# Two transformer layers with top-1 and top-2 experts: no stage of its own between the first attention and the first experts, and no normalized rows in DRAM

### What is the reference?

```python
def _L0_attn_ref(x, Wq, bq, Wk, bk, Wv, bv, Wo, bo):        # 16 heads of 8
    Q, K, V = [(x @ W.T + b).reshape(B, S, H, dk) for W, b in ((Wq, bq), (Wk, bk), (Wv, bv))]
    scores = jnp.einsum('bqhd,bkhd->hbqk', Q, K)
    attn = jax.nn.softmax(scores, axis=1)
    return jnp.einsum('hbqk,bkhd->bqhd', attn, V).reshape(B, S, dm) @ Wo.T + bo

def _L0_ffn_ref(x, gate_w, gate_b, w1, b1, w2, b2):          # 8 experts, top 1
    top1 = jnp.argmax(xf @ gate_w.T + gate_b, axis=-1)
    for e in range(n_experts):
        y = jax.nn.relu(xf @ w1[e].T + b1[e]) @ w2[e].T + b2[e]
        out = out + jnp.where((top1 == e)[:, None], y, 0)

xn = _layernorm(x)
x = x + _L0_attn_ref(xn, ...) + _L0_ffn_ref(xn, ...)
xn = _layernorm(x)
x = x + _L1_attn_ref(xn, ...) + _L1_ffn_ref(xn, ...)
```

### What was edited?

- The first block stores no normalized rows. It keeps scale and shift of all rows (`rs0`, `sh0`) in SBUF. In the attention the tile `xr` is loaded from x, and ScalarE normalizes it and writes the destination numbers after unit 1 of each head.
- The third block is gone. The small loads go out on ScalarE's queue at the start of the attention; GpSimd writes the spare rows and makes the masks there too. The weights of the first experts are loaded during the last head, into the SBUF of the q and k slot that this head does not use. The tables are made by VectorE behind the last sums, and the padding rows are written by GpSimd behind the last scatter, both in the attention's block.
- The first experts load on ScalarE's queue, ahead of their first copy, the whole of x and of the attention's output (4 MB each), which the fifth block had loaded by tiles, and the shared expert's weights.
- In the fifth block scratch tiles lie in the first experts' weights, and only the experts' output is loaded by tiles.

```diff
-                def store_norm(t, q):
-                    sp.wait_ge(a_xn, t + 1)
-                    settle(sp, settled)
-                    sp.dma_start(xn0_d[:, bass.ds(t * SUB, SUB), :], xn[:, q, :, :]).then_inc(a_xnd[q], 16)
...
-                    act.copy(xn[:, q, :, D:DR].bitcast(U32), dest0[:, bass.ds(t * SUB, SUB)].unsqueeze(2))
...
-            qk = sb("qk", [KROWS, 2, 2, T], BF16, ph)
+            qk0 = w0[0:KROWS, :, :, :].rearrange("p a e h -> p (a e h)").bitcast(BF16)\
+                .rearrange("p (a t) -> p a t", a=2)
+            qk1 = sb("qk1", [KROWS, 2, T], BF16, ph)
+            qk = [qk0, qk1]
...
-                    sp.dma_start(xr[:, s, :, :], xn0_d[:, bass.ds(h * SUB, SUB), :]).then_inc(b_xr[s], 16)
+                    sp.dma_start(xr[:, s, :, 0:D], x[:, bass.ds(h * SUB, SUB), :]).then_inc(b_xr[s], 16)
...
+                    if is_last(h, H):
+                        sp.wait_ge(b_s2, 32 * (H - 1))
+                        settle(sp, settled)
+                        sp.dma_start(w0[:, 0, :, :], w1_0).then_inc(c_w0, 16)
+                        sp.dma_start(w0[:, 1, :, :].rearrange("p e (c d) -> p e c d", c=HC), w2_0).then_inc(c_w0, 16)
...
                 inverse(last, 3)
+                dve.wait_ge(b_norm, 4 * H - 3)
+                for part in table_parts(dve):
+                    part()
+                dve.wait_ge(c_s, 16 * SMALL)
+                dve.tensor_tensor(b2x[:], b2x[:], bo_bc[:].unsqueeze(1).broadcast_to([P, E, D]), ALU.add)
...
                         if j == 1:
                             if started(h, 2):
                                 act.wait_ge(b_sc[s], 32 * (h - s))
+                            act.wait_ge(b_xr[s], 8 * (h - s) + 16)
+                            for n in range(SUB):
+                                act.activation(xr[:, s, n, 0:D], xr[:, s, n, 0:D], ACT.Identity,
+                                               bias=sh0[:, h, n:n + 1], scale=rs0[:, h, n:n + 1])
+                            act.copy(xr[:, s, :, D:DR].bitcast(U32), dest0[:, h * SUB:(h + 1) * SUB].unsqueeze(2))
                             act.copy(idx[:, s, :], row0[:, bass.ds(h * SUB, SUB)]).then_inc(b_idx, 1)
...
+                act.dma_start(b2x[:], b2_0.partition_broadcast(P)).then_inc(c_s, 16)
+                act.dma_start(bo_bc[:], bo.partition_broadcast(P)).then_inc(c_s, 16)
+                act.dma_start(wqkv[:], W_qkv).then_inc(c_s, 16)
...
                 act.wait_ge(b_qk[0][0], LOADS)
                 store_v(act, VPART * len(V_AT))
...
+                pad_fill(pool)
+                link = chain(pool, c_m, 0)
+                link(pool.memset(mdiag[:], 1.0))
...
                 sweep(H, body)
+                pad_rows(pool)
                 for s in range(2):
                     pool.wait_ge(b_sc[s], 16 * SUB * NT // 2)
+                pads_written(pool)
...
+                    if layer == 0:
+                        half = TT // 2
+                        for u in range(2):
+                            act.dma_start(oT[:, :, u * half:(u + 1) * half],
+                                          oT_p[:, u, :].rearrange("d (t r) -> d t r", t=NT)).then_inc(c_x, 16)
+                        x2_v = x2[:].rearrange("p (t u b) d -> p u t (b d)", t=NT, u=2)
+                        for u in range(2):
+                            act.dma_start(x2_v[:, u, :, :],
+                                          x_p[:, u, :, :].rearrange("p (t b) d -> p t (b d)", t=NT)).then_inc(c_x, 16)
+                        act.dma_start(ws[:, 0, :], sh_w1).then_inc(c_ws, 16)
+                        act.dma_start(ws[:, 1, :].rearrange("p (c d) -> p c d", c=HC), sh_w2).then_inc(c_ws, 16)
...
-                    sp.dma_start(oT[:, q, :].rearrange("p (u r) -> p u r", u=2),
-                                 oT_p[:, :, bass.ds(t * 2 * P, 2 * P)]).then_inc(d_x[q], 16)
                     sp.dma_start(ye[:, q, :, :].rearrange("p (u b) d -> p u b d", u=2),
                                  y0_v[:, :, bass.ds(t * 2, 2), :]).then_inc(d_x[q], 16)
-                    sp.dma_start(rows_of(t).rearrange("p (u b) d -> p u b d", u=2),
-                                 x_p[:, :, bass.ds(t * 2, 2), :]).then_inc(d_x[q], 16)
```

More of the change, by code:

```diff
@@ L170, in layer_kernel @@
         bs1 = sb("bs1", [P, NB1], I32)
+        w0 = sb("w0", [P, 2, E, HID])
+        bo_bc = sb("bo_bc", [P, D])
+        b1c = sb("b1c", [P, E * HC])
+        b2x = sb("b2x", [P, E, D])
+        wqkv = sb("wqkv", [P, 3 * D])
+        bqk1 = sb("bqk1", [P, 2])
+        bv1 = sb("bv1", [P, D])
+        lnw = sb("lnw", [P, D])
+        lnb = sb("lnb", [P, D])
+        mdiag = sb("mdiag", [P, P])
+        mcross = sb("mcross", [P, P])
+        c_w0 = sem("c_w0")
+        c_w1 = sem("c_w1")
+        c_ws = sem("c_ws")
+        c_x = sem("c_x")
+        c_s = sem("c_s")
+        c_m = sem("c_m")
+        SMALL = 9
+        rs0 = sb("rs0", [P, NT, SUB])
+        sh0 = sb("sh0", [P, NT, SUB])
         vstack = ExitStack()
@@ L208, in layer_kernel @@
             a_xT = sem("a_xT")
-            a_xnd = [sem(f"a_xnd{i}") for i in range(4)]
             a_dest = sem("a_dest")
@@ L241, in body @@
                     if started(t, 4):
-                        store_norm(t - 4, q)
+                        sp.wait_ge(a_xn, t - 3)
+                        settle(sp, settled)
                     load_x(t, q)
@@ L252, in _ @@
                     sp.wait_ge(a_pd[s], 16 * NT)
-                for q in range(4):
-                    sp.wait_ge(a_xnd[q], 4 * NT)
             @block.gpsimd
@@ L460, in pad_fill @@
                 pool.memset(fill[:, :, 0:D], 0.0).then_inc(r_fill, 1)
-                pool.iota(fill[:, :, D:DR].bitcast(U32), [[P, E + SPARE], [0, 1]], base=start,
+                pool.iota(fill[:, 0:SPARE, D:DR].bitcast(U32), [[P, SPARE], [0, 1]], base=start + E * P,
                           channel_multiplier=1).then_inc(r_fill, 1)
-                pool.wait_ge(r_fill, 2 * calls + 2)
+                pool.wait_ge(r_fill, 3 * calls + 2)
                 pool.dma_start(xs[E * REG:E * REG + SPARE * P, :].rearrange("(j p) d -> p j d", p=P),
-                               fill[:, E:E + SPARE, :]).then_inc(r_dma, 16)
+                               fill[:, 0:SPARE, :]).then_inc(r_dma, 16)
             def pad_rows(pool):
+                pool.wait_ge(r_dma, 16 * (E + 1) * calls + 16)
+                settle(pool, settled)
+                pool.iota(fill[:, 0:E, D:DR].bitcast(U32), [[P, E], [0, 1]], base=start,
+                          channel_multiplier=1).then_inc(r_fill, 1)
                 pool.wait_ge(r_pad, calls + 1)
+                pool.wait_ge(r_fill, 3 * calls + 3)
+                settle(pool, settled)
                 for e in range(E):
@@ L472, in pad_rows, with pads_written @@
                         in_=fill[:, e, :], in_offset=None).then_inc(r_dma, 16)
+            def pads_written(pool):
                 pool.wait_ge(r_dma, 16 * (E + 1) * (calls + 1))
@@ L477, in table_parts, with pad_numbers @@
                 last = end[(E.bit_length() - 1) % 2]
-                def block_counts():
+                def pad_numbers():
                     dve.wait_ge(r_lane, calls + 1)
@@ L482, in block_counts @@
                     dve.tensor_copy(pad[:], padf[:]).then_inc(r_pad, 1)
+                def block_counts():
                     link(dve.tensor_tensor(cnt[:], free[:], region[:], ALU.subtract))
@@ L583, in layer_kernel @@
             LOADS = 2 * NPART * 16
+            room = Ex[:, 0, :, :].rearrange("p q b -> p (q b)")[:, 0:3 * NB0 * E + E * NS * TOPK]
+            pad_fill, pad_rows, pads_written, table_parts = blocks("r0", 0, rows0, T, xs0_d, eb0, bs0, NB0, room, ph)
             oT_v = oT_d.rearrange("(n d) (h g c q) -> n d g c h q", d=DK, g=NBG, c=BG, h=2)
@@ L883, in body @@
                             evac(h - 1, j // 2, 1)
+                act.dma_start(b2x[:], b2_0.partition_broadcast(P)).then_inc(c_s, 16)
+                act.dma_start(bo_bc[:], bo.partition_broadcast(P)).then_inc(c_s, 16)
+                act.dma_start(wqkv[:], W_qkv).then_inc(c_s, 16)
+                act.dma_start(bqk1[:, 0:1], b_qkv[0:D].rearrange("(p a) -> p a", a=1)).then_inc(c_s, 16)
+                act.dma_start(bqk1[:, 1:2], b_qkv[D:2 * D].rearrange("(p a) -> p a", a=1)).then_inc(c_s, 16)
+                act.dma_start(bv1[:], b_qkv[2 * D:3 * D].partition_broadcast(P)).then_inc(c_s, 16)
+                act.dma_start(lnw[:], ln_w.partition_broadcast(P)).then_inc(c_s, 16)
+                act.dma_start(lnb[:], ln_b.partition_broadcast(P)).then_inc(c_s, 16)
+                act.dma_start(b1c[:], b1_0).then_inc(c_s, 16)
                 act.wait_ge(b_qk[0][0], LOADS)
@@ L898, in low_part @@
                     pool.tensor_tensor(ml[:, j, :], nm[:, j, :], mh[:, j, :], ALU.subtract).then_inc(b_m, 1)
+                pad_fill(pool)
+                link = chain(pool, c_m, 0)
+                link(pool.memset(mdiag[:], 1.0))
```

(74 more changed lines are left out.)

84 lines of the change are left out of this document (29 added, 55 removed).

### What does the profiler show before the change?

How to read it: one execution, slowest core, us unless ns; L and a number is a source line. 1 busy time by engine, 2 the same in 40 slices (tenths; PEclk the granted TensorE clock), 3 DMA queues, 4 the chain that set the end, 5 groups by cost and what they waited for, 6 DMA issues and landing times. The chain is left out here.

```text
span 1634.8 us, 41334 instructions
## 1 busy us (share of the span) xinstructions
PE 1378.5 (84%) x14738; PEld 1080.3 (66%) x14739; DVE 1104.2 (68%) x1865; ACT 725.1 (44%) x1565; POOL 1050.2 (64%) x763
## 2 busy tenths in 40 slices
PE   6848999999999999998179985989998399999970
PEld 4635666666666666665179984877676289999970
DVE  5548999999999999999345653764743233333329
ACT  7814555555555555555034433542333134444430
POOL 6714888888888888889634444546777634444440
PEclk9969999999999999999589996998999799999995
DMA  7963333333333333320543316301111122222228
GB/s 227 301 187 80 79 86 85 88 86 86 87 86 88 86 87 86 87 61 16 125 137 94 101 56 193 117 22 43 41 48 46 38 65 64 66 67 64 67 63 293
DMA packets 113325, 155.16 MB, mean 95 GB/s; under 512 B 18080, under 2 KB 84896, under 8 KB 108576
## 3 DMA queue, kind: packets, MB, share of 16 engines
q1 hardware_dynamic: 88352, 115.03, 25.9%
q0 software_dynamic: 13600, 28.45, 5.4%
q10 hardware_dynamic: 11232, 9.73, 1.9%
HBM read 95.33 MB, written 57.82 MB: 94 GB/s over the span
## 5 line engine op out<-in xcount | busy, mean ns | idle before, releaser
L913 POOL TENSOR_TENSOR V<-Ex,R 128x4096 f32<-128x4096 f32 x64 | 476.1, 7439 | 74.0 <-DVE R L793 73.9
L871 ACT ACTIVATE Ex<-pB 128x512 f32<-128x512 f32 x512 | 305.5, 597 | 266.2 <-PE pB L682 257.9
L771 DVE TENSOR_REDUCE mg<-pA 128x128 f32<-128x2048 f32 x128 | 288.8, 2257 | 10.8 <-PE pA L665 10.8
L787 DVE TENSOR_REDUCE Z<-Ex 128x64 f32<-128x2048 f32 x128 | 290.7, 2273 | 3.3 <-ACT Ex L871 3.1
L682 PEld LDWEIGHTS pB<-qk 72*128 72x128 bf16 x2048 | 157.4, 97 | 123.0 <-issue 1.4
L1067 POOL DMA_INDIRECT y_d<-x1yb,x1xb x136 | 130.9, 963 | 151.7 <-DVE x1yb L1182 147.1
L682 PE MATMUL pB<-qk 72*128 72x128 bf16 x2048 | 198.7, 219 | 0.0
L677 PE MATMUL pB<-mh,identb 128*128 128x512 bf16 x512 | 197.1, 385 | 0.2
L677 PE MATMUL pB<-ml,identb 128*128 128x512 bf16 x512 | 193.9, 379 | 0.0
L692 PE MATMUL pO<-V,Vh 128*8 128x128 f32 x4096 | 161.3, 278 | 14.1 <-POOL V L913 14.1
L665 PE MATMUL pA<-qk 72*128 72x128 bf16 x2048 | 140.6, 223 | 37.0 <-DVE mg L771 37.0
(11 more groups left out here) (259 smaller groups left out, 2256.2 us busy)
## 6 DMA issues: line engine op xcount, KB each, us to landing
qk<-qs_d SPq DMA_DIRECT2D x96, 192.0 KB
qk<-ks_d SPq DMA_DIRECT2D x96, 192.0 KB
x1xb<-xs_d SPq DMA_DIRECT2D x136, 64.5 KB
f_ye<-y_d SPq DMA_DIRECT2D x16, 512.0 KB, 4.5
qs_d<-parts SPq DMA_DIRECT2D x16, 384.0 KB, 3.0
ks_d<-parts SPq DMA_DIRECT2D x16, 384.0 KB, 3.1
x0xb<-xs_d SPq DMA_DIRECT2D x72, 64.5 KB
xn_d<-xn SPq DMA_DIRECT2D x16, 258.0 KB, 3.3
```

The source lines that it names most:

```text
L771: dve.tensor_reduce(mg[:, :, g], pA[:].rearrange("p b q -> p q b"), AX.X, ALU.max).then_inc(b_red, 1)
L787: dve.tensor_reduce(Z[:, q], Ex[:, j, q, :], AX.X, ALU.add).then_inc(b_sum, 1)
L871: act.activation(Ex[:, j, :, BG * g:BG * (g + 1)], pB[:, g % 2, :, :].rearrange("p b q -> p q b"), ACT.Exp).then_inc(b_exp, 1)
L913: pool.tensor_tensor(En[:, j % 2, :, :].rearrange("p b q -> p q b"), Ex[:, j, :, :], R[:, j % 2, :].unsqueeze(2).broadcast_to([P, P, B]), ...
```

### How long did it take before?

| what | before |
|---|---|
| median of 3 runs | 1638.84 us |
| profiled execution: its own time, its span | 1636.61 us, 1634.8 us |
| busy: TensorE (PE), VectorE (DVE), ScalarE (ACT), GpSimd (POOL) | 84%, 68%, 44%, 64% |
| ScalarE in the first block: normalizing one tile of 512 rows | 4 instructions, 1.64 us |
| ScalarE in the first block: copy of the destination numbers | 0.19 us, the next instruction starts 0.10 us after it |
| direct loads: q and k parts, 96 each | 192 KB each |
| stores of normalized rows | 16, 258 KB each |
| last direct matmul of the attention, first ScalarE copy in the first experts | 792.7 us, 826.07 us |

### Did it help?

Run time stayed within half a per cent, up by 0.45%.

| | before | after |
|---|---|---|
| median (15 runs each) | 1638.84 us (1633.22 to 1643.46) | 1646.21 us (1640.46 to 1649.83) |
| ratio after to before, 95% interval | | 1.0045 (1.0030 to 1.0059) |
| span of the profiled execution | 1634.8 us | 1641.9 us |

What follows compares the result with a forecast made beforehand. The prediction saw four places with different limits, the border between attention and experts giving most. Its terms, -15 - 7 + 5 + 1 + 6 - 3 = -13 us, gave 1626 us, between 1610 and 1639 us.

Steps and rivals of the forecast that it cites:

- The step that failed: Head of the first experts: six issues, 8.4 MB on ScalarE's queue, compete with row loads and result stores; 6 us lost.
- The border between attention and experts: Between last scatter and first expert rows: pad rows follow the scatter directly, experts start near 808 us, 15 us earlier.
- The first block: First block, ScalarE: without stores of normalized rows, 5 us of store waits gone and 1.6 us of copies; 7 us gained.
- The head of the attention: Between 90 and 120 us: some 1.5 MB added where first q and k loads are awaited; 5 us lost.
- The attention's pace: Attention heads: ScalarE's added 1.8 us a head falls into its waits; 1 us lost in all.
- The fifth block: Start of the fifth block: one load awaited before the first sum instead of three; 3 us gained.
- The sentence on the other side: Experts and attention: 8.4 MB delay row loads, costing 25 us not 6; insert adds 0.5 us a head (8 us); 1652 us.

### Why was the prediction wrong?

Forecast was 1626 us (1610 to 1639) and a gain; measured were 1646.21 us, 1.0045 times the kernel before.

**The main cause.** The change issues six loads, 8.9 MB, on ScalarE's queue at the head of the first expert stage, ahead of ScalarE's first copy of a block of 128 rows. ScalarE's instruction stream was held in these issues from 812.01 to 836.22 us, while the DMA engines moved 324 GB/s, and the first up-projection came 25.0 us after the first row load, where it had come after 5.2. Of these 20 us, 15.5 are ScalarE's hold after the rows of the second block of 128 had arrived, and some 4 are those rows themselves, which arrived 9.1 us after the first row load instead of 4.9. With the loads of the attention's output and x put back to tiles in the next stage, and all else of the change kept, the kernel took 1630.12 us, 0.9946 times the kernel before: the burst turns a gain of 9 us into a loss of 7.

**The step that failed** is the one that priced this burst at 6 us ("six issues, and these compete with the row loads and result stores"). Measured between the two traces it cost 19.9 us at the head of the stage. The prediction names competition for the DMA engines and gives no working for its 6 us; that an issue can hold ScalarE's own instructions is not in it. The issue of a 256 KB load took 0.33 us with nothing ahead and 7.68 us with 4 MB on their way. In the changed kernel the six issues took 0.38, 2.02, 7.7, 7.5, 5.95 and 0.46 us, and each of the three longest ended within 0.3 us of the landing of an older 2 MB load of the same queue. The loads were off the path by their data, which is wanted more than 150 us later, and on it by their place in an instruction stream.

**It is the burst, not the engine and not the bytes.** Issued by GpSimd, idle at that time, the same six loads left ScalarE free at once, and yet the kernel took 1644.00 us: counted from the first row load, the rows of the second block of 128 came 7.3 us later than without the burst, and later ones held TensorE for 8.72 us more. With half of the burst, and still on ScalarE's queue, the kernel took 1634.55 us, 4 more than with none, and its first up-projection came 12.4 us after the first row load. With the output and x cut into 32 pieces of 256 KB between the row loads, the same bytes cost TensorE nothing in the body of the stage (118.92 us busy of 124, with 150 GB/s moved, against 118.86 with 90 GB/s), and the kernel took 1623.98 us, 0.9899 times the kernel before. That it is shorter than the 1630.12 us without these loads in the stage is not put down to the pieces: at like granted clocks the two kernels take the same time within 2 us (1632.10 at 0.927 against 1630.11 at 0.927, 1623.14 at 0.936 against 1624.64 at 0.936). How the wait divides between a held engine and late rows depends on who issues.

The Trainium skill, page DMA: Bandwidth & Descriptors, section Issuing engines are not separate DMA queues, says that loads started by scalar, sync or gpsimd run on the same 16 DMA engines and interleave, and that several issuing engines save only the time on the sequencer, "which is usually small relative to the DMA itself". With the first half the runs agree: moving the issue to GpSimd brought 2 us, inside the noise. The second half does not fit here: in the burst the time on ScalarE's sequencer was 24.2 us, of some 31 us from the first issue to the last landing.

**The border between attention and experts: right in kind, 3 us too much.** Forecast were 15 us from having no stage of its own there, measured 11.8 (from the last scatter to the first row load 33.85 us before, 22.09 after). The sum took the 17.3 us of pad rows as following the last scatter at once and the experts as following them at once. In between lay 1.3 us from the last scatter to the first pad row (an index instruction and the gap behind it), and some 2 us at the end: the last pad row was issued by 804.13 us and, with the 6.76 us that the last one took to land before, was in by about 810.9, and the first row load came at 813.00.

**The first block: right in sign, far too much.** Forecast were 7 us for its missing stores; it ended 1.5 us earlier here, and 2.3 us earlier in the kernel before with only the normalized rows' part of the change, which took 1635.46 us, 0.9984 times the kernel before. ScalarE's waits for stores of q and k parts went from 10.3 us to 8.8. The traffic of the first 90 us fell from 258 to 218 GB/s, 16% (the forecast had a fifth), but the two long waits add up to 8.8 us in both kernels. They follow the two large stores of the attention's values V: in the changed kernel those are issued at 42.40 and 72.73 us, and the waits of 3.49 and 5.34 us end at 52.25 and 82.87. In the kernel before they are issued at 44.00 and 74.26 us, and waits of 3.17 and 5.64 us end at 53.74 and 84.82. That V's stores cause them is read from this order only; no run took them away.

**The head of the attention: right, 2 us too much.** Forecast was a loss of 5 us from small loads and spare rows that meet the first q and k loads, measured 3.1. From the first load to the first score matmul it took 14.6 us (110.09 - 95.47) against 11.0 before and 11.0 with the normalized rows' part alone, which lacks these loads.

**The attention's pace: right.** Forecast was 1 us over all heads for the normalizing that ScalarE now does there; measured were 0.2 us between the two traces and 1.0 us with the normalized rows' part alone. VectorE stays busy 568.49 of 580 us; ScalarE's added work, forecast at 1.8 us a head and measured at some 1.4 (19.2 us between 120 and 700 us of the span, 14 heads of about 41 us), falls into its waits.

**The fifth block: right.** Forecast were 3 us from waiting for one load and not three before its first sum, measured 2.9 up to the first sum with the projection. 1.0 us of it is lost again up to the end, and 0.9 us were gained in the body of the first experts; no run explains either.

**The sentence on the other side** put the burst at 25 us instead of 6. That this is near the 19.9 us measured is luck: its mechanism was row loads delayed beyond their lead of eight blocks, at 191 GB/s for 44 us. Here 324 GB/s were moved while ScalarE was held, and TensorE waited for ScalarE. Rows that came late held TensorE by themselves only where the six loads were issued by GpSimd and ScalarE was free. Its second part, 0.5 us a head for the insert, did not occur.

### What carries over to other kernels?

A load whose data is wanted late is not off the critical path for that: ask in whose instruction stream its issue stands, what stands behind it there, and what small load wanted now shares the DMA engines with it. Put large early loads in pieces between the loads that the stage lives on, or leave them to the stage that needs them, and check that the stage's busy engine keeps its share. Here either of the two turned 7 us of loss into a gain of 9 us or more. When a stall is blamed on total traffic, look first at what was issued just ahead of it. Before a gain of a few microseconds is put down to an edit, compare executions at like granted clock.

### What did the runs show of the hardware that had not been expected?

- In these runs, once two loads of 2 MB were on their way, the next issue on ScalarE's queue ended only as an older load of that queue landed. In the changed kernel the first two loads of 2 MB landed at about 822.4 and 829.6 us and the third at about 835.7, and the third, fourth and fifth issue ended at 822.2, 829.8 and 835.7; with half of the burst the third issue ended at 820.6 us and the first load landed at about 820.9. The issue behind the fifth, with some 2.4 MB on their way, took 0.46 us. In all ScalarE was held 24.2 us for 8.9 MB in six loads and 11.5 us for 4.7 MB in four. Whether bytes, packets or the number of loads set the limit, no run separates.
- GpSimd was not held: it issued the same six in 6.0 us (814.21 to 820.20). But the first store of a result, issued 12.5 us later, was followed by the load that waits for it only after 14.8 us, where it took 2.7 us without the burst on that queue.
- Two VectorE instructions of eight elements a partition, which took 0.26 and 0.25 us when they began after GpSimd's product of 128x4096, took 4.72 and 5.79 us beside it and ended with it; a reduction beside the same product took its normal 1.22 us. By the Trainium skill, page SBUF — State Buffer, section Who interferes with whom, `copy` and `tensor_scalar` can, in some modes, want the port pair that VectorE shares with GpSimd, and whichever of the two comes second then waits for the other's whole instruction; `tensor_reduce` never contends on this chip; the trace agrees with both.
